# A selective-scan kernel in which TensorE sums the prepared values in PSUM, GpSimd multiplies 192 of 1024 columns by C, and VectorE does the depthwise convolution

**Trace summary.** One profiled execution on the slowest core, in us unless ns is written; L12 is line 12 of the kernel. 1 busy time (PEld: TensorE's weight loads), 2 busy tenths in 40 slices (PEclk: granted clock), 3 DMA queues, 4 the chain that ended last, 5 costly groups with the idle time before them and its releaser, 6 DMA issues. The chain is left out here.

```text
span 8559.8 us, 130326 instructions
## 1 busy us (share of the span) xinstructions
PE 6821.7 (80%) x41552; PEld 2527.7 (30%) x41584; DVE 7067.2 (83%) x6838; ACT 5128.5 (60%) x7567; POOL 3680.2 (43%) x1881
## 2 busy tenths in 40 slices
PE   7977777777777777777755479899898999989777
PEld 2322222222222222222222222232232223222344
DVE  2119999999999999999945588888798888879688
ACT  2335555555555555555535358787787878778522
POOL 0018888888888888898810000000000000000266
PEclk9989999999999999999977679999999999999999
DMA  3234444444444444444455510101101010101122
GB/s 105 74 127 168 170 168 160 168 170 168 160 168 170 166 160 170 168 168 161 168 182 186 174 28 19 36 19 32 29 24 31 24 31 18 35 27 27 41 68 65
DMA packets 405156, 905.59 MB, mean 106 GB/s; under 512 B 71866, under 2 KB 173114, under 8 KB 404554
## 3 DMA queue, kind: packets, MB, share of 16 engines
q1 hardware_dynamic: 404828, 900.88, 31.7%
HBM read 747.68 MB, written 152.99 MB: 105 GB/s over the span
## 5 line engine op out<-in xcount | busy, mean ns | idle before, releaser
L1542 DVE TENSOR_REDUCE at_top<-at_ring 128x2 f32<-128x1024 f32 (+2 forms) x2384 | 2615.6, 1129 | 356.4 <-PE at_ring L1365 228.2
L1489 ACT ACTIVATE at_weights<-at_ring,d 128x1024 f32<-128x1024 f32 (+3 forms) x2304 | 2384.0, 1041 | 595.5 <-PE at_ring L1388 376.7
L733 POOL TENSOR_TENSOR ss_drive<-ss_b_sb,ss_dx 128x1024 f32<-128x1024 f32 x1028 | 2409.6, 2356 | 397.8 <-DVE ss_h L827 364.0
L827 DVE TENSOR_TENSOR_SCAN ss_h<-ss_ps_decay,ss_carry,ss_drive 128x1024 f32<-128x1024 f32 x1025 | 2403.3, 2345 | 64.8 <-POOL ss_drive L733 60.1
L654 ACT ACTIVATE ss_ps_decay<-ss_delta,d 128x512 f32 (+1 forms) x2053 | 1399.3, 682 | 1375.5 <-DVE ss_h L827 1375.5
L539 PE MATMUL ss_ps_y<-ss_hc,c 128*128 128x512 f32 x4104 | 1984.5, 604 | 137.4 <-POOL ss_bc L782 137.4
L1535 POOL TENSOR_TENSOR at_o_out<-at_o_sb,at_inverse 128x512 f32<-128x512 f32 x64 | 81.3, 1270 | 3644.0 <-DMA at_inverse<-shares 3644.0
L1436 PE MATMUL at_ps_o<-at_weights,at_v_sb 128*32 128x256 f32 (+2 forms) x16896 | 1384.0, 400 | 14.7 <-ACT at_weights L1489 13.9
L836 DVE TENSOR_TENSOR ss_hc<-ss_h,ss_ps_c 128x1024 f32<-128x1024 f32 x1025 | 1251.9, 1221 | 78.5 <-PE ss_ps_c L529 40.5
L529 PE MATMUL ss_ps_c<-ss_bc,c 96*128 (+1 forms) x2052 | 634.4, 391 | 782.3 <-DVE ss_hc L836 761.9
L1375 PE MATMUL at_ring<-at_k_sb,at_q_sb 48*128 48x512 f16 (+3 forms) x4768 | 912.9, 381 | 178.7 <-DVE at_top L1542 48.5
(11 more groups left out here) (195 smaller groups left out, 6213.6 us busy)
## 6 DMA issues: line engine op xcount, KB each, us to landing
ss_b_sb<-b_rows SPq DMA_DIRECT2D x1032, 512.0 KB, 3.7
cb_y<-scan_out SPq DMA_DIRECT2D x20, 2048.0 KB, 10.6
ss_x_in<-scan_in SPq DMA_DIRECT2D x66, 512.0 KB, 5.8
scan_in<-cf_dir SPq DMA_DIRECT2D x16, 2048.0 KB, 6.9
scan_out<-ss_y_sb SPq DMA_DIRECT2D x64, 512.0 KB, 5.9
ex_att<-attended SPq DMA_DIRECT2D x68, 256.0 KB, 2.8
at_v_sb<-values SPq DMA_DIRECT2D x65, 256.0 KB, 2.8
values<-cb_v_sb SPq DMA_DIRECT2D x64, 256.0 KB, 2.2
```

The source lines that it names most:

```text
L733: nc.gpsimd.tensor_tensor(drive[:, n % RING, :], b_sb[:, n % RING, :], dx[:, ds(half(q), STEP)], ALU.mult).then_inc(driven, 1)
L827: nc.vector.tensor_tensor_scan(h[:, n % 2, :], decay_of(n), drive[:, n % RING, :], initial=carry[:, ds(((q % SCAN_CHUNKS + SCAN_CHUNKS - 1 ...
L1489: nc.scalar.activation(weights[:, x % 2, p, :, off:BANK], ring[place][:, :].rearrange("p (e q) -> p e q", q=BANK)[:, :, off:BANK], ACT.Exp ...
L1542: nc.vector.reduce_max(top[:, :, p, t, kk], ring[slot][:, :].rearrange("p (e q) -> p e q", q=BANK)[:, :, 0:width], AX.X).then_inc(maxed, 1)
```

**Old kernel.**

| | us |
|---|---|
| median of 3 runs (8565.38 to 8578.05) | 8576.29 |
| the profiled execution, its own time | 8561.77 |
| its span in the trace | 8559.8 |

**Computes.**

```python
# one branch
l = relu(bn(conv3x3(bn(silu(conv1x1(left))))))
l = relu(bn(conv3x3(l)))
l = relu(conv1x1(l))
# the other
xh, z = split(in_proj(silu(bn(conv1x1(right)))))
xh = silu(depthwise3x3(xh) + dw_b)           # per channel, 9 taps
xs = [rows, columns, rows backward, columns backward]   # 4 directions
dts, Bs, Cs = x_proj(xs)                      # 16 states
delta = softplus(dt_proj(dts) + dt_b)
# for each image, direction, channel, state, over 4096 tokens:
h = exp(delta * A) * h + (delta * u) * B
y = sum_over_states(h * C) + D * u
```

**Patch.**

- Scan, preparation: the sums go to TensorE, which accumulates them in PSUM by identity matrices (log, positive part and correction for delta; the rests of the bf16 split of B and C). ScalarE reads the results out by halves of 512 columns. GpSimd keeps two sums a chunk (rest_e, dx) of six.
- Scan, states: GpSimd multiplies the last 192 of 1024 columns of h by C, from rows of C that SyncE loads spread over the partitions (a load of 128 x 192 values for each state); VectorE multiplies the other 832. h and h * C are kept for 4 states, not 2. A drive is made 2 states ahead, not 3, and the second half of the sum over the states waits for GpSimd's share.
- Front: the input projection of xh is one product for a group; ScalarE copies it into a padded tile; VectorE does the depthwise convolution, 9 multiply-adds over each 512 columns, while TensorE does the dense convolutions. The copies into the padded tile for TensorE's taps go.
- Attention: the steps of the inversions move back by two to eight steps in the first blocks.
- Semaphores of the preparation and the scan are freed with a barrier.

```diff
+                    if g:
+                        h = g - 1
+                        pe.wait_ge(in_silu, first + h + 1)
+                        pe.wait_ge(xh_copied, first + h)
+                        nc.tensor.matmul(ps_xh[:, :], xh_w, act_in[:, h % 2, :], start=True, stop=True).then_inc(xh_done, 1)
+                        pe.wait_ge(gate_silu, first + h)
+                        nc.tensor.matmul(ps_gate[:, :], gate_w, act_in[:, h % 2, :], start=True, stop=True).then_inc(gate_done, 1)
...
-                        pe.wait_ge(xh_silu, first + g)
-                        for t in range(PRODUCTS):
-                            last = product(ps_xh[:, :], pad_r, g, taps, P, t)
-                        last.then_inc(xh_done, 1)
-                        pe.wait_ge(gate_silu, first + g)
-                        nc.tensor.matmul(ps_gate[:, :], gate_w, window(pad_r, g, 1, 1), start=True, stop=True).then_inc(gate_done, 1)
...
+                    if g:
+                        h = g - 1
+                        act.wait_ge(xh_done, first + h + 1)
+                        nc.scalar.activation(inner(pad_x, h, ALL), rows_of(ps_xh[:, :]), ACT.Copy).then_inc(xh_copied, 1)
...
+                        if h % 2:
+                            act.wait_ge(tapped, (b * (CHUNKS // 2) + h // 2 + 1) * PAIR_TAPS)
+                            if h == 1:
+                                act.wait_ge(dirs_stored, b * DIRS * 16)
+                            nc.scalar.activation(dirs[0][:, (h - 1) * BANK:(h + 1) * BANK], mixed[:, h // 2 % 2 * 2:h // 2 % 2 * 2 + 2, :], ACT.Silu,
+                                                 bias=WEIGHTS.of(w, "dw_b")).then_inc(xh_silu, 2)
...
+            def depthwise(b, g):
+
+                pair = b * (CHUNKS // 2) + g // 2
+                dve.wait_ge(xh_copied, b * CHUNKS + min(g + 3, CHUNKS))
+                dve.wait_ge(xh_silu, b * CHUNKS + max(g - 2, 0))
+                for t in range(TAPS):
+                    for i in range(2):
+                        out = rows_of(mixed[:, g // 2 % 2 * 2 + i, :])
+                        near = window(pad_x, g + i, t // 3, t % 3)
+                        if t == 0:
+                            nc.vector.tensor_scalar(out, near, taps[:, 0:1], None, ALU.mult).then_inc(tapped, 1)
+                        else:
+                            dve.wait_ge(tapped, pair * PAIR_TAPS + 2 * t + i - 1)
+                            nc.vector.scalar_tensor_tensor(out=out, in0=near, scalar=taps[:, t:t + 1], in1=out,
+                                                           op0=ALU.mult, op1=ALU.add).then_inc(tapped, 1)
...
+                for g in range(0, CHUNKS, 2):
+                    depthwise(b, g)
 
                 dve.wait_ge(xh_silu, first + CHUNKS)
+                dve.wait_ge(dirs_stored, b * DIRS * 16)
...
 RING = 4
-B_AHEAD = RING + 3
-DRIVE_AHEAD = RING - 1
+B_AHEAD = RING + 2
+DRIVE_AHEAD = RING - 2
+POOL_SHARE = 192
+KEPT = 4
...
-        DT, SIZE, BC, RAW, SMALL, PLUS, ONE, LOG = (1, 3), (2, 4), (5, 7), (6, 8), 5, 6, 7, 8
-        REST_E, MAIN, DELTA, HI, REST, DX, MID, SPLIT, SKIP = 8, 9, 10, 9, 11, 12, 12, 14, 13
+        DT, SIZE, SMALL, LOG, PLUS, ONE, REST_E = (1, 2), (2, 3), 5, 6, 8, 9, 10
+        BC, RAW, HI_OUT, MID, MID_OUT, SPLIT = (3, 6), (4, 7), (4, 7), (5, 8), (5, 8), (6, 9)
+        DELTA, DELTA_COPY, DX, SKIP = (9, 11), (11, 12), 13, 14
         ROW_STORE, FIRST_ROW = 9, STATES - B_AHEAD
+        DVE_SHARE = STEP - POOL_SHARE
 
         def direction(q):
             return (q // SCAN_CHUNKS) % DIRS
+
+        def kept(n):
+
+            return KEPT - 1 if n == 0 or n >= KEPT else 1
...
+            def load_c(n, q):
+                sp.dma_start(c_sb[:, n % RING, :], b_rows[q % 2, STATES + n, DVE_SHARE:STEP].unsqueeze(0).to_broadcast([P, POOL_SHARE])
+                             ).then_inc(c_loaded[n % RING], 16)
...
+                    v = s + RING - 1
+                    sp.wait_ge(share_done, share_due)
+                    sp.wait_ge(b_stored, 16)
+                    load_c(v % STATES, j + v // STATES)
...
+            def prep_rest(q, i):
+                pe.wait_ge(raw_done, q * HALVES + i + 1)
+                pe.wait_ge(hi_done, q * HALVES + i + 1)
+                nc.tensor.matmul(ps_prep[0:96, :], ident16, hi[:, bank(i)], start=False, stop=False,
+                                 skip_group_check=True).then_inc(rest_done, 1)
...
+            def sum_logs(q, i):
+                if i == 0:
+                    pe.wait_ge(bc_split, (q + 1) * HALVES)
+                else:
+                    pe.wait_ge(delta_done, q * HALVES + i)
+                pe.wait_ge(log_done, q + 1)
+                nc.tensor.matmul(ps_prep[:, :], ident, log1[:, bank(i)], start=True, stop=False)
+                nc.tensor.matmul(ps_prep[:, :], ident, pos[:, bank(i)], start=False, stop=False)
+
+            def sum_rest_e(q, i):
+                pe.wait_ge(rest_e_done, q + 1)
+                nc.tensor.matmul(ps_prep[:, :], ident, rest_e[:, bank(i)], start=False, stop=True).then_inc(delta_summed, 1)
...
-            def sum_state(n, i):
-                nc.tensor.matmul(ps_y[:, bank(i)], ident, hc[:, n % 2, bank(i)], start=False, stop=(n == STATES - 1)).then_inc(summed, 1)
+            def sum_state(n, m, i):
+                if i == HALVES - 1:
+                    pe.wait_ge(share_done, m + 1)
+                nc.tensor.matmul(ps_y[:, bank(i)], ident, hc[:, n % KEPT, bank(i)], start=False, stop=(n == STATES - 1)).then_inc(summed, 1)
...
-            def prep_hi(q):
-                act.wait_ge(raw_done, (q + 1) * HALVES)
-                act.wait_ge(rest_done, q)
-                nc.scalar.activation(hi[:, :], raw[:, :], ACT.Identity, scale=part_a).then_inc(hi_done, 1)
...
+            def prep_hi(q, i):
+                act.wait_ge(bc_done, q * HALVES + i + 1)
+                act.wait_ge(rest_done, q * HALVES)
+                nc.scalar.activation(hi[:, bank(i)], ps_prep[0:96, :], ACT.Identity, scale=part_a).then_inc(hi_done, 1)
...
+                act.wait_ge(delta_summed, summed_due)
+                nc.scalar.activation(delta[:, ds(half(q) + i * BANK, BANK)], ps_prep[:, :], ACT.Copy).then_inc(delta_done, 1)
...
-            def prep_main(q):
-                pool.wait_ge(log_done, q + 1)
-                nc.gpsimd.tensor_tensor(main[:, :], log1[:, :], pos[:, :], ALU.add).then_inc(main_done, 1)
...
+            def share(n, m, turn, first=False):
+
+                scanned_due, loaded_due = worked_out(pool, m + 1), worked_out(pool, (turn + 1) * 16)
+                if not first:
+                    summed_due = worked_out(pool, (m - kept(n)) * HALVES)
                 pool.wait_ge(start, 1)
-                if j is not None:
-                    pool.wait_ge(c_done, spread_due)
-                pool.wait_ge(mid_done, mid_due)
-                nc.gpsimd.tensor_tensor(bc[:, ds(half(q), STEP)], rest[:, :], mid[:, :], ALU.add).then_inc(bc_split, 1)
+                if not first:
+                    pool.wait_ge(summed, summed_due)
+                pool.wait_ge(scanned, scanned_due)
+                pool.wait_ge(c_loaded[n % RING], loaded_due)
+                nc.gpsimd.tensor_tensor(hc[:, n % KEPT, DVE_SHARE:STEP], h[:, n % KEPT, DVE_SHARE:STEP], c_sb[:, n % RING, :],
+                                        ALU.mult).then_inc(share_done, 1)
...
                     if u == STATES:
                         pool.wait_ge(dx_done, j + 2)
+                    if s > 1:
+                        share(s - 1, m0 + s - 1, j * (STATES // RING) + (s - 1) // RING)
...
-                    if s == MAIN:
-                        prep_main(j + 1)
-                    if s == REST:
-                        prep_rest(j + 1)
-                    if s == DELTA:
-                        prep_delta(j + 1, j)
                     if s == DX:
                         prep_dx(j + 1, j)
-                    if s == SPLIT:
-                        prep_split(j + 1, j)
+                share(0, m0 + STATES, (j + 1) * (STATES // RING))
...
-                    dve.wait_ge(summed, (m - 1) * HALVES)
-                nc.vector.tensor_tensor(hc[:, n % 2, :], h[:, n % 2, :], ps_c[:, :], ALU.mult).then_inc(multiplied, 1)
+                    dve.wait_ge(summed, (m - kept(n)) * HALVES)
+                nc.vector.tensor_tensor(hc[:, n % KEPT, 0:DVE_SHARE], h[:, n % KEPT, 0:DVE_SHARE], ps_c[:, 0:DVE_SHARE], ALU.mult).then_inc(multiplied, 1)
...
+                    dve.wait_ge(share_done, m - kept(n))
...
-INVERT_STEPS = [STEPS[1] + 1, STEPS[2] - 1] + [STEPS[i] + 3 for i in range(2, QBLOCKS)]
+INVERT_STEPS = [STEPS[1] + 3, STEPS[2] + 3, STEPS[3] - 1, STEPS[3] + 9] + [STEPS[i] + 3 for i in range(4, QBLOCKS)]
```

More of the change, by code:

```diff
@@ L39 @@
 PRODUCTS = 6
+TAPS = 9
 DIRS, STATES, DT_RANK = 4, 16, 4
@@ L189, in _ @@
                                            op0=ALU.mult, op1=ALU.mult)
+    nc.clear_and_free_semaphores([loaded, products, exp_done, chain])
+    nc.all_engine_barrier()
```

(116 more changed lines are left out.)

131 lines of the change are left out of this document (61 added, 70 removed).

**After the run.** Change in run time: -3.6%.

The changed kernel takes 8263.86 us (median of 4 runs, 8259.07 to 8266.04) against 8577.15 us before (4 runs, 8565.38 to 8578.05): a ratio of 0.9637, 95% interval 0.9620 to 0.9654, so 3.6% faster. Its profiled execution took 8266.04 us with a span of 8264.2 us, 295.6 us less than the span before. The medians are 313.3 us apart; what follows splits the 295.6 us between the two profiled executions.

A forecast was written before the change was run, and what follows sets the result against it. The prediction took VectorE as the scan's bound, with GpSimd a close second, and TensorE as full in the front. Its sum was 8576 - 205 (scan) - 140 (front) - 10 (attention) = 8221 us, range 8100 to 8400.

The forecast's parts named there:

- -205 us in the scan: Scan: VectorE's multiply loses 192 of 1024 columns, an estimated 0.20 us a state, 205 us in all.
- -140 in the front: Front: TensorE loses depthwise products and VectorE takes multiply-adds; net 35 us an image, 140 us in four.
- -10 in attention: Attention: an estimated 10 us less from fewer waits.
- the forecast 0.20 us: Scan: VectorE's multiply gets shorter by 0.20 us a state, at most 0.23 at 1.19 ns a column.
- GpSimd's new work: Scan: 16 shares a chunk on GpSimd, 0.59 us each; its 52 us a chunk just fit VectorE's 53.
- The waits at the turn of a chunk: Scan: removed waits for the late split and TensorE's new waits for GpSimd and ScalarE counted as even.
- The forecast of TensorE's work: Front: depthwise products of about 47 us an image go; one product a group returns, 8 us, hidden in part.
- VectorE's multiply-adds: Front: 72 an image at 0.6 us each, 45 us, beside the dense convolutions, whose ends they roughly meet.
- The strongest way to the slower side: Scan: GpSimd becomes the limit at 60 us a chunk; front gains only 30 us; about 8730 us; slower 0.04.
- the slope between 512 and 1024 columns: Scan: GpSimd's share cost estimated from 1270 ns for 512 columns and 2356 for 1024, giving 0.59 us each.

**Why the prediction was right in sum and wrong in its parts.**

The prediction was 8221 us with a range of 8100 to 8400, by -205 us in the scan, -140 in the front and -10 in attention. The measured time was 8263.86 us. The direction and the range held. Each of the three terms was off, and that the sum came within 43 us is in part luck: of the 53 us too much in the scan and the 66 in the front, 67 too little in attention made up more than half.

**The main cause of the gain: the scan, 151.7 of 295.6 us.** VectorE runs a scan and a multiplication by C for each state in turn. The stage of 1024 states went from 3660.7 to 3509.0 us because VectorE multiplies 832 columns instead of 1024 and GpSimd the other 192. The multiply fell by the forecast 0.20 us (1221 to 1021 ns), and GpSimd's new work fitted as forecast (592 ns a share). What failed was the step from the multiply's saving to the step's: 3.516 us a state became 3.373, 0.143 us less and not 0.200. The prediction took VectorE's queue as the only bound and looked at GpSimd for the next one. The next bound was ScalarE, which is busy only 64% of the span. It makes the decay of each state in two halves, and the late half goes into a PSUM bank that the running scan still reads, so it starts behind that scan, and the next scan waits for it: scan 2.35 us, 0.10 to the start of the late decay, 0.69 for it, 0.23 to the next scan, 3.37 us in all. Before the change that way was 0.15 us shorter than the one through the multiply, so it showed in no wait; 0.20 us taken from the multiply uncovered it. Three runs carry this. With half of the late decay's columns left out the step was 3.32 us, the multiply's own bound, and the kernel took 8189.5 us. With the wait for GpSimd's share taken off VectorE nothing changed, 8266.5 us. With only 128 columns on GpSimd the multiply grew by 0.066 us, but the kernel took only 7 us more, 8270.9. In the changed kernel no run gave VectorE all 1024 columns back; what the first 128 columns are worth is read from the kernel before. The waits at the turn of a chunk, which the prediction had counted as even, were: a chunk took 0.9 us more than 16 undisturbed steps before and 0.8 after.

The Trainium skill, page "VectorE: DVE Perf Modes", section "Two Vector instructions with no wait between them", distinguishes instructions that are held until all earlier Vector instructions have finished from others that are not; the section above it says of the others that they start earlier. The trace agrees as far as it goes: the scan's record begins 83 ns before the end of the multiply's wherever the multiply bounds the step (before the change, and with the short decay or the share of 128 columns), and 31 ns before it where the decay does. So an idle time of zero between two VectorE records does not prove that VectorE is the bound.

**Attention, forecast 10 us, measured 77.4.** This was the largest relative miss, and the trace of the kernel before had the number. VectorE works in order; at a fixed step it inverts softmax sums that come back from memory, and in 16 of its 64 inversions the sums had not landed: 76.9 us of waits, up to 7.0 each, with the score maxima, the matrix products and the exponentials queued behind them. The prediction dismissed moving four of these steps with an estimate that rested on no row. With the steps set two to eight later, the waits were 5.6 us and attention 77.4 us shorter. With the old steps put back in the changed kernel the waits were 76.5 us and the kernel took 8349.3 us, 85.4 more. About 71 us of waits thus went with 77 us of time and came back with 85, so they were worth at least their length, though in the kernel before VectorE was busy only 2658.7 of the stage's 3142.3 us and TensorE 2841.9.

**The front, forecast 140 us, measured 74.2, and 11.7 of them went back before the first scan.** An image took 137.7 us before and 122.8 after, 14.9 less instead of 35. The forecast of TensorE's work, 47 us of depthwise products less and 8 us of projections more, was nearly right: its busy time per image (the union of the records) fell by 35.9 us, from 125.9 to 90.0, and VectorE's multiply-adds, 162.4 us busy for 243 of them, 0.67 each, fitted beside it. What failed was the step that took the exposed waits as small. TensorE's idle time per image rose from 11.7 to 32.8 us. By the order of the program the depthwise products had filled TensorE's waits while ScalarE read the dense results. Without them each group showed about 1.7 us, 15.4 us an image instead of 2.6. The turned copies on VectorE now come after the last group of the dense convolutions, and TensorE waits 6.0 us for the next image's copies. These two are read from the traces and the order of the program; no run tested them. And the gate's third buffer was not free for 8.9 us, with 7.6 us of idle time on TensorE, since SyncE's in-order queue held the gate's stores behind the next image's loads; with two more buffers the front ended 22.0 us earlier and the kernel took 8250.5 us. The waits cost clock as well. In the second image the granted TensorE clock fell from 2.4 to 1.2 GHz at 144.3 us, in the wait for the copies, and at 168.2 us, in the wait for the gate, and came back 6.8 us later each time; behind the second wait a product took 1.06 us instead of 0.59. In all it stood at the lower level for 17 us of that image, against 10 in the kernel before. Behind the front, the first product of the scan stage starts 19.7 us after the front's last instruction (15.6 before): the last of the image's 2 MB stores, behind two that were issued 4.4 and 2.2 us ahead of it, took 15.8 us to land, against 11.0. From that product to the first scan it is 37.3 us (29.7 before): by the timeline ScalarE and TensorE now take turns through one PSUM bank, half by half.

On the queue: the Trainium skill, page "DMA: Bandwidth & Descriptors", section "Queues, rings and completion order", says that SyncE has one ring on each DMA engine and that each engine consumes descriptors in ring order. The trace fits this, and no run tests it: in the second image the loads issued behind three stores of 2 MB took SyncE 13.0 us for eight issues, and the gate's store that followed let ScalarE go on 5.0 us after its issue.

**The strongest way to the slower side did not come.** It had GpSimd's shares and drives cost 0.5 us a state more than by the slope between 512 and 1024 columns. The share took 592 ns against 590 by the slope, and the drives 2355 ns, unchanged.

**What to carry to other kernels.**

Before a term "saved per step times steps" is written down, measure in one step of the timeline every way from one instance of the loop-carried instruction to the next, those through engines that look idle too, and cap the saving at the gap to the second longest; here that gap was 0.15 us under a saving of 0.20, and a third of the moved columns were worth 7 us. Before judging a change of order small, read the list of waits of each engine that works in order and that others queue behind, even if it is not the busiest: with 71 of 76.9 us of waits for one DMA gone, attention was 77.4 us shorter. When work moves off a full engine, look for what it had been covering: in this front, more than half of the freed 35.9 us came back as idle time.

**What the runs showed of the hardware that was not expected.**

- From the recorded end of a ScalarE activation to the start of the VectorE scan that waited for it: 0.228 us in the undisturbed steps, within 0.002 (0.233 in the second step of a chunk, before the change as well). From a scan's end to the start of the activation that waits for it: 0.10 us.
- An activation of 512 columns took 692 ns, and of 256 columns 478 ns, in this place: half of the columns took 31% off.
- The multiply of 128 x 1024, 896 and 832 took 1221, 1087 and 1021 ns, a straight line of 1.04 ns a column; GpSimd's multiply of 1024, 512, 192 and 128 columns took 2356, 1270, 592 and 457 ns.
- SyncE needed up to 5.5 us to issue one load while 2 MB stores were under way (median 0.9 us).
